# Attention block with a folded three-matrix FFN: big weights by column halves and tiles, paced over the first head pair

## The diff under test

The `w1t` matrix comes in two column halves of four parts each and `w2` in eight column tiles, each part half as large as a quarter before. None of it is asked for before pair 0: the first half of `w1t` and then `w2` come one part at each of the steps 1 and 3 of pair 0, and the second half of `w1t` after the first fold unit. The fold units run all tiles of one half and then of the other. The bias is loaded in pair 1. The slices for pair p + 2 are asked for at three chunks instead of one (5, 6, 7 in pair 0, else 1, 2, 3). `load_slice(1, 1)` moves from group 0 to group 1. The matmuls of a guard are put ahead of the turn of the attention output and its evictions behind. The tail's ring begins at bank 0 instead of bank 7, and the three output units that are done early are for (4,1), (5,0), (5,1).

```diff
@@ guard2 (guard1 and guard3 in the same manner) @@
-            need(VE, mm, g_in.get("g2_read"))
-            m = g_in["g2"] = s_ve.inc(VE.reduce_max(g2[0:2, :], bank[b][0:2, TA:TA + 128], axis=AX.X))
...
+            def evict():
+                need(VE, mm, g_in.get("g2_read"))
+                m = g_in["g2"] = s_ve.inc(VE.reduce_max(g2[0:2, :], bank[b][0:2, TA:TA + 128], axis=AX.X))
...
+            return evict
@@ unit_w12 @@
             for k in range(NK):
-                need(TE, A_in[k // 2], B_in[k // 2])
-                ins = TE.matmul(bank[b], B_k[:, k, 128 * e:128 * (e + 1)],
-                                A_k[:, k, 512 * ch:512 * (ch + 1)], start=(k == 0), stop=(k == NK - 1))
+                need(TE, A_in[(ch, k // 2)], B_in[e | 1])
+                ins = TE.matmul(bank[b], B_e[:, e, k, :], A_h[:, ch, k, :], start=(k == 0), stop=(k == NK - 1))
...
+            if (e, ch) == (0, 0):
+                for i in range(4):
+                    quarters.append(lambda t, i=i: load_half_quarter(1, i, [fold["w12_mm"], t]))
@@ the opening stage @@
             if g == 0:
-                w_in[(1, 1)] = load_slice(1, 1)
                 ln1_turn(6, SE, s_se)
...
             elif g == 1:
+                w_in[(1, 1)] = load_slice(1, 1)
                 bv = first_proj(2, 0, 1)
...
-        A_in, B_in = [], []
+        A_in, B_in = {}, {}
+        def load_half_quarter(ch, i, after):
+            need(GP, *after)
+            c0 = 4096 * ch + 1024 * i
+            A_in[(ch, i)] = d_A[i].inc(GP.dma_start(bufA[:, c0:c0 + 1024], big_d["w1t"][:, c0:c0 + 1024]))
+        def load_columns(e, after):
+            need(GP, *after)
+            B_in[e] = d_B[e // 2].inc(GP.dma_start(bufB[:, 1024 * e:1024 * (e + 1)],
+                                                   big_d["w2"][:, 1024 * e:1024 * (e + 1)]))
         for i in range(4):
-            for got, dst, sems, wn in ((A_in, bufA, d_A, "w1t"), (B_in, bufB, d_B, "w2")):
-                if i == 0:
-                    got.append(load_quarter(dst, sems, wn, i, []))
-                else:
-                    quarters.append(lambda t, got=got, dst=dst, sems=sems, wn=wn, i=i: got.append(
-                        load_quarter(dst, sems, wn, i, [t])))
-        bias_in = d_b.inc(GP.dma_start(biasb[:], bias_d.partition_broadcast(128)))
+            quarters.append(lambda t, i=i: load_half_quarter(0, i, [t]))
+        for e in range(NK):
+            quarters.append(lambda t, e=e: load_columns(e, [t]))
@@ the order of the folds, the early units @@
-            folds.append(lambda j=j: unit_w12(j // 2, j % 2))
+            folds.append(lambda j=j: unit_w12(j % NK, j // NK))
...
-                for t, fh in ((4, 0), (4, 1), (5, 0)):
+                for t, fh in ((4, 1), (5, 0), (5, 1)):
@@ the loop over steps @@
-            if (c, step) == (1, 0) and p + 2 < NP:
-                for n in (1, 0, 2):
-                    need(GP, proj_mm[(n, p)])
-                    w_in[(n, p + 2)] = load_slice(n, p + 2)
-            if quarters and step % 2 and (step == 1 or p == 0):
-                quarters.popleft()(pv_mm[t0 - 1])
+            if (p, c, step) == (1, 3, 0):
+                bias_in = d_b.inc(GP.dma_start(biasb[:], bias_d.partition_broadcast(128)))
+            if (step == 0 and c in ((5, 6, 7) if p == 0 else (1, 2, 3))) and p + 2 < NP:
+                n = (1, 0, 2)[(c - 1) % 4]
+                need(GP, proj_mm[(n, p)], pv_mm.get(t0 - 1))
+                w_in[(n, p + 2)] = load_slice(n, p + 2)
+            if quarters and (step == 1 or (p == 0 and step == 3)):
+                quarters.popleft()(pv_mm.get(t0 - 1))
...
+            evict = guard(p + 1, PV0, False) if guard and p + 1 < NP else None
             if step in (1, 2) and prev[0] >= 0:
                 turn_half(*prev, step - 1)
...
-            if guard and p + 1 < NP:
-                guard(p + 1, PV0, False)
+            if evict:
+                evict()
@@ the tail @@
-        ring["i"] = FL0
+        ring["i"] = 0
```

More of the change, by code:

```diff
@@ L113, in build_program @@
         B_k = bufB[:].rearrange("p (k n) -> p k n", k=NK)
+        A_h = bufA[:].rearrange("p (h k n) -> p h k n", h=2, k=NK)
+        B_e = bufB[:].rearrange("p (e k n) -> p e k n", e=NK, k=NK)
         C_k = bufC[:].rearrange("p (k n) -> p k n", k=NK)
@@ L296, in guard1 @@
                 g_mm[(n, p)] = s_te.inc(ins)
-            need(VE, g_mm[(1, p)], g_in.get("gm_read"))
-            g_in["gm"] = bank_free[b] = s_ve.inc(VE.tensor_reduce(
-                gm[:], bank[b][:, GA:GA + 2 * NT].rearrange("p (n t) -> p n t", n=2), AX.X, ALU.max))
+            def evict():
+                need(VE, g_mm[(1, p)], g_in.get("gm_read"))
+                g_in["gm"] = bank_free[b] = s_ve.inc(VE.tensor_reduce(
+                    gm[:], bank[b][:, GA:GA + 2 * NT].rearrange("p (n t) -> p n t", n=2), AX.X, ALU.max))
+            return evict
         def guard2(p, b, own):
@@ L304, in guard2, with evict @@
                                                       start=own, stop=True, skip_group_check=True))
-            need(VE, mm, g_in.get("g2_read"))
-            m = g_in["g2"] = s_ve.inc(VE.reduce_max(g2[0:2, :], bank[b][0:2, TA:TA + 128], axis=AX.X))
[L307 to L310, removed]
+            def evict():
+                need(VE, mm, g_in.get("g2_read"))
+                m = g_in["g2"] = s_ve.inc(VE.reduce_max(g2[0:2, :], bank[b][0:2, TA:TA + 128], axis=AX.X))
+                if not own:
+                    need(VE, m)
+                    m = s_ve.inc(VE.memset(bank[b][:, TA:TA + 128], 0.0))
+                bank_free[b] = m
+            return evict
         def guard3(p, b, own):
@@ L315, in guard3, with evict @@
                                                       start=own, stop=True, skip_group_check=True))
-            need(VE, mm, exp_done.get(p - 2))
-            cb_in[p] = bank_free[b] = s_ve.inc(VE.tensor_copy(cb[p % 2][:], bank[b][:, GA:GA + 1]))
+            def evict():
+                need(VE, mm, exp_done.get(p - 2))
+                cb_in[p] = bank_free[b] = s_ve.inc(VE.tensor_copy(cb[p % 2][:], bank[b][:, GA:GA + 1]))
+            return evict
         fold = {"w12": [], "w123": {}}
@@ L323, in unit_w12 @@
             b = next_bank()
+            assert A_in[(ch, 3)] and B_in[e | 1]
             for k in range(NK):
-                need(TE, A_in[k // 2], B_in[k // 2])
-                ins = TE.matmul(bank[b], B_k[:, k, 128 * e:128 * (e + 1)],
-                                A_k[:, k, 512 * ch:512 * (ch + 1)], start=(k == 0), stop=(k == NK - 1))
+                need(TE, A_in[(ch, k // 2)], B_in[e | 1])
+                ins = TE.matmul(bank[b], B_e[:, e, k, :], A_h[:, ch, k, :], start=(k == 0), stop=(k == NK - 1))
                 if k < NK - 1:
@@ L721, in build_program @@
             next(values)
-        guard1(0, next_bank(), True)
+        guard1(0, next_bank(), True)()
         for t in range(BATCH):
             emit_qk(t)
-        guard2(0, next_bank(), True)
+        guard2(0, next_bank(), True)()
         for _ in range(8):
             next(values)
-        guard3(0, next_bank(), True)
+        guard3(0, next_bank(), True)()
         run(values)
@@ L906, in _rows, with _columns @@
     return np.ascontiguousarray(w.reshape(NK, 128, -1).transpose(1, 0, 2).reshape(128, -1))
+def _columns(w, parts):
+    w = np.asarray(w, dtype=np.float32)
+    return np.ascontiguousarray(w.reshape(NK, 128, parts, -1).transpose(1, 2, 0, 3).reshape(128, -1))
 def _slices(w):
@@ L920 @@
         "wp": _rows(L0_attn_Wp),
-        "w1t": _rows(np.asarray(L0_ffn_weight, dtype=np.float32).T),
-        "w2": _rows(L0_ffn_aux_weight1),
+        "w1t": _columns(np.asarray(L0_ffn_weight, dtype=np.float32).T, 2),
+        "w2": _columns(L0_ffn_aux_weight1, NK),
         "w3": _rows(L0_ffn_aux_weight2),
```

## The computation

```python
x = x + _L0_attn_ref(_layernorm(x), Wq, Wk, Wv, Wp)   # x: (8, 2048, 1024) f32, 16 heads of 64
x = x + _L0_ffn_ref(_layernorm(x), weight, aux_weight1, aux_weight2, bias)
# attn: softmax((x@Wq)(x@Wk).T / 8) @ (x@Wv), then x + out @ Wp
# ffn:  tanh(((x @ weight) @ aux_weight1) @ aux_weight2 + bias)
```

## The kernel as it stood

| | |
|---|---|
| median of 3 runs | 697.9 us (697.02 to 698.15) |
| the profiled execution's own time | 698.99 us |
| span of its slowest core (core 6) | 697.4 us |
| median of cores 0 to 3, of cores 4 to 7 | 694.5 us, 693.9 us |
| PE busy, ACT busy (core 6) | 651.5 us (93%), 596.4 us (86%) |
| ACT waiting for score matmuls, 78 to 110 us | 5.9 us, 5 times |
| the same, 110 to 575 us | 8.7 us, 21 times |
| ACT busy in 68 to 110 us, cores 0 to 7 | 39.03, 38.77, 39.05, 39.59, 38.77, 38.80, 36.06, 39.05 us |

### One profiled run, no edit

How to read it: one execution, slowest core, us unless ns; L and a number is a source line. 1 busy time by engine, 2 the same in 40 slices (tenths; PEclk the granted TensorE clock), 3 DMA queues, 4 the chain that set the end, 5 groups by cost and what they waited for, 6 DMA issues and landing times.

```text
span 697.4 us, 22351 instructions; the slowest of 8 cores (692.7 to 697.4 us)
## 1 busy us (share of the span) xinstructions
PE 651.5 (93%) x9076; PEld 435.4 (62%) x9190; DVE 286.1 (41%) x750; ACT 596.4 (86%) x604; POOL 125.1 (18%) x163
## 2 busy tenths in 40 slices
PE   4799889999999999999999999999999999899997
PEld 4566666667666766676667666766667666444443
DVE  4753323333334333433333333333433354666554
ACT  3567979999999999999999999999999999443544
POOL 8641100000000001000000000003000022566654
PEclk9999999999999999999999999999999999999999
DMA  8965920111010006410111010032330000344333
GB/s 240 295 98 94 156 50 2 17 17 17 3 17 2 3 2 105 80 18 1 18 17 18 2 17 2 3 92 93 61 63 2 3 1 4 122 150 151 122 121 122
DMA packets 13492, 41.91 MB, mean 60 GB/s; under 512 B 1616, under 2 KB 2000, under 8 KB 13392
## 3 DMA queue, kind: packets, MB, share of 16 engines
q0 software_dynamic: 5904, 15.21, 13.8%
q1 hardware_dynamic: 7200, 25.17, 10.6%
q10 hardware_dynamic: 288, 0.10, 0.1%
HBM read 46.76 MB, written 8.39 MB: 79 GB/s over the span
## 4 chain that ended last, share of the span: by engine, by line
PE 89%; issue 4%; DMA 2%; DVE 1%; ACT 1%; POOL 1%; SPq 0%; DVEq 0%; ACTq 0%; POOLq 0%
PE sc L374 19%; PE pv L400 18%; PE fl L219 14%; PE fl L257 8%; PE sc L580 5%; PE fl L326 4%; PE fl L345 4%; PE sc L478 4%; PE fl L478 4%; DMA aoT<-x 2%; PE sc L219 2%; PE fl L580 1%; PE pv L425 1%; PE pv L580 1%; PE pv L293 1%
## 5 line engine op out<-in xcount | busy, mean ns | idle before, releaser
L386 ACT ACTIVATE P<-sc,cb 128x1024 bf16<-128x1024 f32 x512 | 523.6, 1126 | 17.3 <-PE sc L374 14.7
L400 PEld LDWEIGHTS pv<-v,P 128*128 128x128 bf16 x4096 | 157.1, 98 | 46.5 <-issue 0.2
L400 PE MATMUL pv<-v,P 128*128 128x65 bf16 x4096 | 167.0, 193 | 0.0
L374 PE MATMUL sc<-qT,kT 64*128 64x256 bf16 x2048 | 157.5, 272 | 4.2 <-ACT P L386 2.5
L374 PEld LDWEIGHTS sc<-qT,kT 64*128 64x128 bf16 x2048 | 78.7, 94 | 29.2 <-issue 6.9
L428 DVE CAST aoT<-pv 128x128 bf16<-128x128 f32 x126 | 36.0, 286 | 77.3 <-PE pv L425 75.8
L257 PE MATMUL fl<-wv,S 128*128 128x128 bf16 x960 | 64.2, 220 | 0.0
L591 ACT ACTIVATE S<-S 128x512 f32<-128x512 f32 x30 | 18.9, 631 | 51.7 <-DVE S L587 51.7
L257 PEld LDWEIGHTS fl<-wv,S 128*128 128x128 bf16 x960 | 54.2, 98 | 12.3 <-issue 12.1
L219 PE MATMUL fl<-S,wq 128*128 128x512 bf16 x196 | 51.7, 380 | 4.7 <-issue 4.7
L219 PE MATMUL fl<-S,wk 128*128 128x512 bf16 x175 | 46.2, 380 | 4.1 <-issue 4.0
(11 more groups left out here) (138 smaller groups left out, 620.7 us busy)
## 6 DMA issues: line engine op xcount, KB each, us to landing
xs<-x SPq DMA_DIRECT2D x22, 512.0 KB, 5.9
out<-S SPq DMA_DIRECT2D x15, 512.0 KB, 2.9
aoT<-x SPq DMA_DIRECT2D x8, 512.0 KB, 10.4
wk<-wqkv POOLq DMA_DIRECT2D x8, 256.0 KB, 8.1
wq<-wqkv POOLq DMA_DIRECT2D x8, 256.0 KB, 6.0
wv<-wqkv POOLq DMA_DIRECT2D x8, 256.0 KB, 4.7
bufA<-w1t POOLq DMA_DIRECT2D x4, 512.0 KB, 10.0
bufB<-w POOLq DMA_DIRECT2D x4, 512.0 KB, 11.0
```

Source lines behind the costliest of these rows:

```text
L374: ins = TE.matmul(sc[s][:, 512 * h + QC * i:512 * h + QC * (i + 1)], kT[p % 2][64 * h:64 * (h + 1), 128 * m:128 * (m + 1)], qT[p % 2][64 * ...
L386: exp_in[t] = s_se.inc(SE.activation(P[t % NPB][:], sc[s][:], AF.Exp, bias=cb[p % 2][:], scale=0.125))
L400: ins = TE.matmul(bank[PV0][:, col:col + 65], P[t % NPB][:, off:off + 128], v[p % 2][:, VW * (2 * m + h):VW * (2 * m + h) + 65], start=(u ...
```

## A guess before measuring

It took TensorE and ScalarE to run almost without a gap in pairs 1 to 6, leaving pair 0, opening and tail: 697.9 - 3.0 + 2.3 - 1.3 = 695.9 us, 8 times in 10 between 692.5 and 699.8.

## Timing with the edit

Change in run time: -0.37%.

The changed kernel takes 695.99 us (median of 10 runs, 694.59 to 697.05), the kernel before 698.06 us (10 runs beside them): ratio 0.9963, with an interval from 0.9953 to 0.9972. It is 2 us faster, but not because one thing became 2 us shorter.

| us | before: median core, core 6 (slowest) | after: median core, core 4 (slowest) |
|---|---|---|
| start to first exponential (opening) | 55.9, 56.6 | 61.6, 62.8 |
| first to last exponential (the 8 pairs) | 536.3, 539.1 | 532.45, 532.5 |
| last exponential to the end (tail) | 101.8, 101.7 | 99.7, 99.8 |
| span | 693.9, 697.4 | 694.0, 695.0 |

What follows compares the result with a forecast made beforehand.

Steps and rivals of the forecast that it cites:

- a gain of 3.0 us in pair 0: Pair 0: half-sized parts, one in two steps, shorten most TensorE stops; 2 to 4 us off the slowest core, 3 counted.
- a cost of 2.3 in the opening: Opening: pair 1's key slice lands at about 39.7 us, TensorE waits 2.7 us, partly hiding a 0.5 us wait; cost 2.3.
- a gain of 1.3 in the tail: Tail's start: the first unit no longer waits 1.35 us for bank 7, as bank 0 is free; gain 1.3 us.
- the order of the guards: The guards' order: worth 0.3 us at most, not counted in the sum.
- The explanation offered: Pair 0: TensorE's stops are instruction fetches standing behind bulk loads while DMA engines are full; ScalarE loses 4.2 us.
- part of the stops would stay: Pair 0: half-sized parts shorten most of the stops, not all; 3 us counted off the slowest core.
- its worst case: Opening and pair 0: slice lands in 8.1 us, TensorE waits 6, clock falls, one core's stops halve; about 701 us.

## Review

### Why the prediction was right, although its terms were not

The prediction said 695.9 us and the kernel took 695.99. It added up a gain of 3.0 us in pair 0, a cost of 2.3 in the opening and a gain of 1.3 in the tail, and held the order of the guards to be worth 0.3 at most. All signs were right. Every size was too small, and the errors cancelled.

**The main cause of the gain: TensorE no longer stops for its own instructions in pair 0.** The explanation offered was that bulk loads keep the DMA engines full and instruction fetches stand behind them. With the column layout and the new order kept and only the loads as dense as before, the kernel took 698.69 us instead of 695.99, and TensorE stopped again on all cores, for up to 2.0 us, in the middle of a group of eight score matmuls, with the DMA share at 0.9 to 1.06. With the loads paced the share is 0.5 and there is no stop. With just the projection slices put together again, none either (695.11 us). So pacing is shown to be the cause, and the slices' pace alone was not what counted; the matrices' parts at the old density without the slices were not run.

That a block of instructions comes late is shown by counts and by the packets of the instruction queue. The stops fall at the same instructions on all cores, with no releaser. Counted with the waits for semaphores, 256 TensorE instructions lie between the two stops of the kernel before, and 768, three times 256, between the two stops with the loads dense again. The instruction queue moved 75 packets with 1.23 MB, 16.4 KB each; 75 times 256 is 19200, and TensorE had 19387 instructions. In the kernel before fifteen of sixteen stops ended 1.4 to 1.7 us after a packet of that queue had landed, with the loads dense again all sixteen ended 1.2 to 1.5 us after one. At the places of those last stops the changed kernel, with the same TensorE instructions, had its packets 1.7 to 4.3 us before they were needed. The two packets on which the kernel before stopped began 4.7 to 6.4 us after the first instruction of the block before them, the same two of the changed kernel 1.5 to 3.8 us after it; they themselves took 0.9 to 1.4 us in both. (These distances are of the cores with all their records.) Why they began late, the traces do not show.

The Trainium skill, in "Runtime: NRT & Kernel Launch", section "Instruction fetch mechanics", says that instructions come in blocks of 16 KiB, which is 256 of them, through a DMA queue of the sequencer; distance and packet size in this trace agree. It also calls the cost mostly hidden; here it was 0.4 to 2.4 us a time while the DMA engines were full. The same skill, in "DMA: Bandwidth & Descriptors", section "Queues, rings and completion order", has each DMA engine take turns between queues by whole packets, which would make a fetch wait behind the bulk packet under way; no run here shows the turns themselves.

**Size of that gain.** The prediction took 3.0 us off the slowest core. By the two traces the wait of ScalarE for scores from 40 to 130 us fell from 6.3 us on the slowest core, and 2.6 to 3.5 on the others, to 1.2 or 1.3 on all. That is 5.0 us on the slowest and 1.4 to 2.3 on the rest. The step that failed was to assume that part of the stops would stay.

**The guards.** Their order was put at 0.3 us or less. ScalarE's waits from 490 to 580 us on core 4 fell from 3.0 us, 0.9 of it for the new bound, to 1.9. In the kernel before:

```profile
ACT P L386 <- PE sc L374: 2.1, 3, 1.6
ACT P L386 <- DVE cb L317: 0.9, 1, 0.9
```

and in the changed kernel there is one line, the same stretch and core:

```profile
ACT P L401 <- PE sc L389: 1.9, 4, 0.8
```

About 1.1 us then, on a path on which ScalarE had no slack. It was read from the two traces and not tried by itself. On core 4 pair 0 (2.2 us) and this stretch together explain 3.3 of the 3.9 us by which the pairs became shorter; the remaining 0.6 is open. It fits that with the loads dense again the pairs took 534.5 us on the median core and not the 536.3 of the kernel before: pacing is worth 2.1 of the 3.8 us there, and the rest comes from other lines of the change.

**The opening.** The prediction let the key slice be asked for at 34.7 us, land 4.7 us later and cost 2.7 us of waiting, less what it hides. The mechanism was right and the landing was even shorter (3.7 us on the slowest core), but a row tile came late and the request went out at 37.0 us there, so that TensorE waited 3.4 us, and 3.2 to 3.9 on six of eight cores (0.7 and nothing on the other two). What was missed is what follows: after the wait the granted clock averages 0.55 over 6 us, and 15 matmuls take 5.97 us instead of 3.40. The fall of the clock stood in the prediction only under its worst case. Together that is 6 us on this core; the median core's first exponential came 5.8 us later. With the slice put back one group earlier, and nothing else, the kernel took 691.96 us: the late slice costs 4.0 us of the time (3.4 by the ratios to the kernel before).

**The tail.** The prediction counted the one wait of 1.35 us for bank 7 and gave the choice of early units no term. With both undone the tail took 101.6 us instead of 99.7, and a second wait of 0.9 us was back, that of the last filler unit in pair 7 for the eviction of the unit before it. With the other early units that output unit has all its eight matmuls instead of one and closes pair 7, and the unit that had waited runs in the tail on another bank. Which of the two undone lines gives how much was not tried.

**Why the sum held.** On the slowest cores: 6.1 us later at the first exponential, 6.6 less in the pairs, 1.9 less in the tail, which gives the 2.4 us between 697.4 and 695.0. The predicted 3.0 + 1.3 - 2.3 = 2.0 has nearly the same sum from smaller parts. The range held the time, but the figure was luck in part.

### What to carry to other kernels

Pace bulk loads so that the DMA engines keep gaps, also where no data wait shows: here 2 to 5 us of stops had no visible releaser, and their common mark was a broken group of like instructions at the same place on every core, a multiple of 256 TensorE instructions apart. Price a new wait in front of TensorE with the clock it costs afterwards, here 2.6 us on top of 3.4. And split a bundled change: this one had 6 us to give, and one line of it, the later key slice, took about 4 back.

### What the runs showed of the hardware that was not expected

In the changed kernel every core has a stretch of the opening at the lower clock, and it is not always the later key slice that brings it. On cores 5 and 6 it began at 25.7 and 25.9 us, before the slice was asked for (at 35.0 and 35.9), as on cores 0, 2 and 6 of the kernel before. Core 5 did not wait for the slice at all. Its windows after the change:

```profile
28.00:32.00 4.00, 4.00 (x36) 3.63 (x34) 3.48 (x12) 1.39 (x2) 2.39 (x4) 0.50 0.99 322
...
36.00:40.00 4.00, 3.89 (x61) 3.37 (x58) 3.42 (x12) 3.64 (x5) 3.38 (x6) 1.00 0.41 66
```

The clock of 0.50 here is the level of 1.2 GHz; from 22 to 26 us, up to its fall, TensorE had been busy for 1.92 of 4 us. It lasted until 32.6 us and held TensorE back: the matmuls on the slice began at 39.24, when it had landed, and this core ended first, at 690.9 us. So the low stretch seems to take the place of the wait instead of adding to it; no run tried that by itself.

TensorE was stopped while the DMA engines were full without reading any of the loaded data: the stops of pair 0 lay in the middle of groups of score matmuls, whose operands are `qT` and `kT`, after three or four of the eight had run.
